# The second cross attention's first two front ends, made inside the coupled attention ahead of it

**Profile.** How to read it: one execution, slowest core, us unless ns; L and a number is a source line. 1 busy time by engine, 2 the same in 40 slices (tenths; PEclk the granted TensorE clock), 3 DMA queues, 4 the chain that set the end, 5 groups by cost and what they waited for, 6 DMA issues and landing times. The chain is left out here.

```text
span 2350.0 us, 47641 instructions
## 1 busy us (share of the span) xinstructions
PE 2131.9 (91%) x15487; PEld 1816.6 (77%) x15487; DVE 1666.7 (71%) x4138; ACT 1269.8 (54%) x2640; POOL 530.5 (23%) x455
## 2 busy tenths in 40 slices
PE   8789999977999997998699999789999999999996
PEld 5578788756999975665588787678888888888885
DVE  2467778775888865666477777677777767677667
ACT  3256666753677744666466667444444444444443
POOL 3200000033111052323100000013333333333333
PEclk9889999998999998999799999899999999999999
DMA  4066676422766631000466665233444444343443
GB/s 120 4 146 132 122 141 132 101 69 72 232 216 216 202 90 36 0 0 1 117 137 132 130 136 139 56 94 95 121 107 108 99 111 122 89 123 84 104 87 95
DMA packets 235961, 253.82 MB, mean 108 GB/s; under 512 B 61073, under 2 KB 227298, under 8 KB 235810
## 3 DMA queue, kind: packets, MB, share of 16 engines
q1 hardware_dynamic: 232258, 242.73, 41.9%
q0 software_dynamic: 3552, 9.18, 1.3%
HBM read 202.95 MB, written 41.55 MB: 104 GB/s over the span
## 5 line engine op out<-in xcount | busy, mean ns | idle before, releaser
L846 ACT ACTIVATE cross_pr<-cross_sc,cross_mn 112x375 f32<-112x375 f32 x512 | 307.8, 607 | 222.5 <-DVE cross_mn L942 219.9
L2514 POOL TENSOR_TENSOR switch_gl<-switch_gb,switch_gh 128x896 fp32r<-128x896 f32 (+1 forms) x124 | 259.0, 2089 | 545.1 <-ACT switch_gh L2710 545.1
L942 DVE CUSTOM_DVE_ANT_0 cross_sc<-cross_ps,cross_masked 112x375 f32<-112x375 f32 x512 | 271.6, 543 | 83.1 <-PE cross_ps L731 80.3
L739 PE MATMUL cross_ps<-all_ident,cross_pr 112*125 112x112 f32 x1536 | 255.3, 275 | 42.5 <-DVE cross_pt L949 41.7
L739 PEld LDWEIGHTS cross_ps<-all_ident,cross_pr 112*125 112x125 f32 x1536 | 232.6, 189 | 67.2 <-DVE cross_pt L949 38.5
L2778 DVE SCALAR_TENSOR_TENSOR switch_vt<-switch_ps,switch_chosen,switch_vt 128x128 f32<-128x128 f32 x448 | 126.2, 344 | 202.0 <-PE switch_ps L107 196.7
L731 PE MATMUL cross_ps<-cross_k,cross_q 96*112 96x376 f32 x512 | 212.9, 417 | 13.8 <-DMA cross_k<-cross_k_dram 11.1
L105 PE MATMUL switch_ps<-switch_gh,switch_ow 128*128 128x448 f32 x512 | 193.2, 377 | 18.7 <-POOL switch_gl L2514 14.7
L106 PE MATMUL switch_ps<-switch_gl,switch_ow 128*128 128x448 f32 x512 | 188.5, 368 | 0.0
L107 PE MATMUL switch_ps<-switch_gh,switch_ow 128*128 128x448 f32 x512 | 188.0, 367 | 0.0
L105 PE MATMUL switch_ps<-switch_vw,switchgates_xh 128*128 128x512 f32 x448 | 184.9, 413 | 2.5 <-ACT switch_vt L2689 2.5
(11 more groups left out here) (415 smaller groups left out, 5552.6 us busy)
## 6 DMA issues: line engine op xcount, KB each, us to landing
switch_gb<-switch_gt_rows SPq DMA_DIRECT2D x124, 448.0 KB, 4.8
experts_w_raw<-in_L_ffn_w_dram SPq DMA_DIRECT2D x42, 1024.0 KB, 5.4
cross_k<-cross_k_dram SPq DMA_DIRECT2D x96, 375.0 KB, 8.2
cross_k_dram<-cross_ks SPq DMA_DIRECT2D x32, 750.0 KB, 4.5
all_place<-in_ctx_dram SPq DMA_DIRECT2D x32, 375.0 KB
cross_q<-cross_q_dram SPq DMA_DIRECT2D x192, 56.0 KB, 4.4
all_place<-in_L_ffn_v_w_dram SPq DMA_DIRECT2D x16, 512.0 KB, 6.4
all_place<-in_L_ffn_o_w_dram SPq DMA_DIRECT2D x8, 1024.0 KB, 7.8
```

Of the source, the lines that this page charges most:

```text
L739: last = nc.tensor.transpose(ps[0:KP, TURNED + h % 2, t * T:(t + 1) * T], pr[:, h % NB, t * KP:(t + 1) * KP], ident[0:T, 0:T])
L846: nc.scalar.activation(pr[:, h % NB, :], sc[:, h % NB, :], ACT.Exp, bias=mn[parity][:, h:h + 1], scale=-1.0).then_inc(exped, 1)
L942: nc.vector.tensor_tensor_reduce(out=sc[:, h % NB, :], in0=ps[0:T, SCORES + h % 2, 0:S2], in1=mask_of[:], scale=-0.25, scalar=3e38, op0=AL ...
L2514: pool.tensor_tensor(gl[u % 2][:, experts, :], gb[buffer_of(u)][:, experts, :], gh[u % 2][:, experts, :].bitcast(F32), ALU.subtract).then_ ...
```

**Timings so far.**

| | before |
|---|---|
| time, median of three | 2355.05 us (2353.12 to 2357.45) |
| the profiled execution | 2351.92 us |
| its span on the core | 2350.0 us |
| mean granted TensorE clock | 0.967 |
| TensorE busy | 2131.9 us (91%) |
| VectorE busy | 1666.7 us (71%) |
| ScalarE busy | 1269.8 us (54%) |
| GpSimd busy | 530.5 us (23%) |

**Task.**

```python
x = _layernorm(x + _L1_attn_ref(x, ...))                       # coupled attention
# second cross attention, ctx_1024 is (16, 375, 256)
q = _to_heads(x @ W_q + b_q)
kv = ctx_1024 @ W_kv + b_kv
k, v = _to_heads(kv[..., :D]), _to_heads(kv[..., D:])
scores = jnp.einsum('bhqd,bhkd->bhqk', q, k) * (1.0 / np.sqrt(16))
scores = jnp.where(~mask_BxS2_bf1[:, None, None, :], -jnp.inf, scores)
A = jax.nn.softmax(scores, axis=-1)
y = jnp.einsum('bhqk,bhkd->bhqd', A, v)                        # heads are joined again
x = _layernorm(x + y @ W_o + b_o)
```

**Modification.** The front's tiles, semaphores and unit functions move into a class that is created before the coupled attention and outlives it; `pe_unit` is shown below, and `act_unit`, `dve_unit` and the `pool_` functions hold the statements that ScalarE's and VectorE's `front` and GpSimd's set-up had. For the first cross attention it is used as before. For the second, the thirteen early units run inside the coupled attention: unit 0 (C0) on TensorE at the end of its last batch but one, units 1 and 2 (C1, Q) in its last batch, and units 3 to 12 (two keys, three values, then C0, C1, Q and two keys of the second batch) among the steps of its tail, with their products in banks FRONT, SCORES and SCORES + 1. In the tail, TensorE now turns the columns of the last batch before the normed rows of the one before. The weights are split in the coupled attention's second batch; GpSimd zeroes the stacked tiles in its first two batches and the values in its last but one, and converts the first mask there. SyncE stores and stacks batch 0 and stores batch 1 at the end of its coupled list; batch 1 is stacked in the cross attention.

```diff
+class CrossFront:
...
+    EARLY = [(-1, u) for u in (C0, C1, Q, K0, K1)] + [(0, u) for u in range(UNITS)]
...
+    def sp_store(self, sp, b, parity, passed):
+
+        wait_apart(sp, passed, (self.f_dve, self.dve_count(b - 1, self.Q)))
+        wait_apart(sp, passed, (self.q_stacked, (b - 1) * self.Q_PARTS * 16))
+        sp.dma_start(self.q_dram[parity][:].rearrange("(c p) t -> p c t", p=P), self.qs[:].bitcast(F32))\
+            .then_inc(self.q_stored, 16)
+        wait_apart(sp, passed, (self.f_dve, self.dve_count(b - 1, self.K1)))
+        wait_apart(sp, passed, (self.k_stacked, (b - 1) * self.K_PARTS * 16))
+        sp.dma_start(self.k_dram[parity][:].rearrange("(c p) s -> p c s", p=P), self.ks[:].bitcast(F32))\
+            .then_inc(self.k_stored, 16)
...
+    def sp_first(self, sp):
+
+        if not self.mask_by_batch:
+            sp.dma_start(self.mask_raw[0][:], self.mask).then_inc(self.mask_loaded[0], 16)
+        else:
+            self.sp_load_mask(sp, 0, 0)
+            self.sp_load_mask(sp, 1, 1)
+        sp.wait_ge(self.stack_zero, 1)
+        self.sp_store(sp, 0, 0, None)
+        self.sp_stack(sp, 0)
+        self.sp_store(sp, 1, 1, None)
+
+    def sp_stack(self, sp, b):
+        self.sp_stack_queries(sp, b, b, None)
+        self.sp_stack_keys(sp, b, b, None)
+        self.sp_load_context(sp, b + 2, b)
...
+    def pe_unit(self, pe, g, parity, u, bank):
+
+        nc = self.nc
+        if u in (self.C0, self.C1):
+            c = u - self.C0
+            if u == self.C0:
+                pe.wait_ge(self.ctx_loaded[parity], (g + 1 - parity) * 8 + 16)
+            for t in range(KT):
+                last = nc.tensor.transpose(bank[:, t * KP:(t + 1) * KP],
+                                           self.cx_raw[parity][:, t, c * P:(c + 1) * P], self.ident[0:KP, 0:KP])
+        elif u in (self.V0, self.V1, self.V2):
+            t = u - self.V0
+            for k in range(DC):
+                last = split_product(nc, bank[0:KP, 0:D], [a[:, k, t * KP:(t + 1) * KP] for a in self.cx],
+                                     [a[:, k, :] for a in self.split[self.VW]], k == 0, k == DC - 1)
+        elif u == self.Q:
+            for m in range(DC):
+                for k in range(DC):
+                    last = nc.tensor.matmul(bank[:, m * T:(m + 1) * T],
+                                            self.w[self.QW][:, k, m * P:(m + 1) * P], self.xt[:, k, ds((g + 1) * T, T)],
+                                            start=k == 0, stop=k == DC - 1)
+        else:
+            if u == self.K0:
+                pe.wait_ge(self.f_dve, self.dve_count(g, self.C1))
+            for k in range(DC):
+                last = split_product(nc, bank[:, 0:self.KEYS],
+                                     [a[:, k, (u - self.K0) * P:(u - self.K0 + 1) * P] for a in self.split[self.KW]],
+                                     [a[:, k, :] for a in self.cx], k == 0, k == DC - 1)
+        last.then_inc(self.f_done, 1)
+
...
+        UNIT_BANK = [FRONT] * 3 + [SCORES, FRONT, SCORES + 1] * 4
...
+                if before < 2:
+                    f.pool_stacks(pool, b)
+                if isinstance(b, int) and b == B - 2:
+                    f.pool_values(pool)
+                    pool.wait_ge(f.mask_loaded[0], 16)
+                    f.pool_convert_mask(pool, 0)
+
+            f.pool_constants(pool)
...
+            def front(n):
+                g, parity, u, bank = front_unit(n)
+                if n == 0:
+                    pe.wait_ge(qj_ready, B)
+                    pe.wait_ge(f.w_low, 2)
+                    pe.wait_ge(f.cx_zero, 1)
+                if UNIT_BANK[n] != FRONT and units_before(n) == 0:
+                    pe.wait_ge(shifted, (B - 1) * G + 3 + UNIT_BANK[n] - SCORES)
+                wait(pe, f.f_dve, units_before(n))
+                f.pe_unit(pe, g, parity, u, bank)
...
+                if last:
+                    front(1)
...
+                if last:
+                    front(2)
+                if isinstance(b, int) and b == B - 2:
+                    front(0)
 
             over_batches(pe, steps)
             turn(B - 1, G - 1)
+            front(3)
             values(B - 1, 1, G - 2)
+            front(4)
             output(B - 2)
             values(B - 1, 1, G - 1)
+            front(5)
+            front(6)
+            turn_columns(B - 1)
+            front(7)
             turn_normed(B - 2)
-            turn_columns(B - 1)
             turn_tokens(B - 1)
+            front(8)
+            front(9)
             output(B - 1)
+            front(10)
+            front(11)
+            front(12)
             pe.wait_ge(xt_ready, B - 1)
             turn_normed(B - 1)
...
+            def front(n):
+                g, parity, u, bank = front_unit(n)
+                if u >= f.C0:
+                    f.act_unit(act, g, u, bank)
+
             def batch(b, parity, before, last):
+                if last:
+                    front(0)
...
+                if last:
+                    front(1)
...
+                if before == 1:
+                    act.wait_ge(f.w_loaded, 16 * 4)
+                    act.wait_ge(f.const_loaded, 16 * 6)
+                    for n in f.w_copied:
+                        f.act_weights(act, n, f.wraw[:, n].rearrange("p a b -> p (a b)"))
...
             evacuate(B - 1, G - 1)
+            front(2)
             copy_output(B - 2)
+            front(3)
+            front(4)
             copy_columns(B - 1)
             normalise(B - 2)
             copy_normed(B - 2)
             copy_output(B - 1)
+            front(8)
+            front(9)
+            front(10)
+            front(11)
             normalise(B - 1)
+            front(12)
             copy_normed(B - 1)
...
+                if before == 1:
+                    for n in f.split:
+                        f.dve_weights(dve, n, f.wraw[:, n].rearrange("p a b -> p (a b)"))
+                    dve.wait_ge(f.const_loaded, 16 * 6)
...
             ch = Chain(dve, chain, B * CHAIN - CHAIN)
+            front(2)
+            front(3)
+            front(4)
             statistics(B - 2, ch)
+            dve.wait_ge(f.v_zero, 1)
+            front(5)
+            front(6)
             divide(B - 1, ch)
+            front(7)
+            front(8)
+            front(9)
             statistics(B - 1, ch)
+            front(10)
+            front(11)
+            front(12)
...
+            if not made:
+                f.sp_first(sp)
+            f.sp_stack(sp, 1)
...
-            for u in (C0, C1, Q, K0, K1):
-                front(-1, 0, u)
-            for u in range(UNITS):
-                front(0, 0 if u in (V0, V1, V2) else 1, u)
+            if not made:
+                for g, u in f.EARLY:
+                    front(g, 1 if g == 0 and u >= C0 else 0, u)
             over_batches(pe, batch)
...
+            stage_cross_attention(nc, "cross1", front1, x, xt, ident, late, True)
```

More of the change, by code:

```diff
@@ L435, in stage_cross_attention @@
+def stage_cross_attention(nc, name, f, x, xt, ident, ahead, made):
     with Stage(nc, name) as s:
+        f.hand_over(s)
         QW, KW, VW, OW = range(4)
[L437 to L442, removed]
@@ L443, in stage_cross_attention @@
-        half = s.sb("half", [T, 1])
[L448 to L456, removed]
@@ L457, in stage_cross_attention @@
-        vv = [s.sb(f"v{b}", [KP, KT, H, 32]) for b in range(2)]
-        mask_raw = [s.sb(f"mask_raw{i}", [T, S2], U8 if mask_by_batch else I32) for i in range(2)]
-        masked = [s.sb(f"masked{i}", [T, S2]) for i in range(2)]
+        w, split, biases, wraw, w_loaded = f.w, f.split, f.biases, f.wraw, f.w_loaded
+        transposed, mask_by_batch, const_loaded = f.transposed, f.mask_by_batch, f.const_loaded
+        qk_bias, v_bias, o_bias = f.qk_bias, f.v_bias, f.o_bias
+        PAIR, KEYS = f.PAIR, f.KEYS
@@ L478, in stage_cross_attention @@
         dve_passed, sp_passed, pool_passed = s.sem("dve_passed"), s.sem("sp_passed"), s.sem("pool_passed")
[L479 to L484, removed]
+        w_turned, w_ready, w_low, cx_zero = f.w_turned, f.w_ready, f.w_low, f.cx_zero
+        const_ready, mask_ready, v_zero, mask_loaded = f.const_ready, f.mask_ready, f.v_zero, f.mask_loaded
+        f_done, f_act, f_dve, stack_zero = f.f_done, f.f_act, f.f_dve, f.stack_zero
+        q_stored, k_stored, q_stacked, k_stacked = f.q_stored, f.k_stored, f.q_stacked, f.k_stacked
         x_stored = s.sem("x_stored")
@@ L505, in stage_cross_attention @@
         VALUES_AT, VALUES_OF_LAST = {8: 0, 12: 1}, {0: 2, 4: 3}
-        Q_PARTS, K_PARTS = 6, 3
+        Q_PARTS, K_PARTS = f.Q_PARTS, f.K_PARTS
         block = s.block()
-        w_copied = [n for n in (KW, VW, QW, OW) if n in split or transposed[n]]
+        w_copied = f.w_copied
         def turned_count(n):
@@ L549, in wait_front_read @@
                 return
-            engine.wait_ge(f_dve, dve_count(g, u))
+            engine.wait_ge(f_dve, f.dve_count(g, u))
         def wait_turned_read(engine, b, h):
```

(124 more changed lines are left out.)

218 lines of the change are left out of this document (154 added, 64 removed).

**Predicted.** Latency was taken to bound the kernel: tail end 1127.9 plus 3.5 for the tail and 2 for barrier and first product gave first scores at 1133.4, 18.2 us earlier. Forecast 2337 us, range 2331 to 2344.

**Effect.** New time over old: 0.9916, so faster.

The change takes 2335.4 us (median of four, 2332.78 to 2336.01) where the kernel before takes 2354.09 (median of four): ratio 0.9916, 95% interval 0.9903 to 0.9928, or 18.7 us less. Forecast were 2337 us, 2331 to 2344.

What follows compares the result with a forecast made beforehand.

Steps and rivals of the forecast that it cites:

- the forecast sum: Last copy at 1127.9 plus 3.5 and 2 us puts the cross attention's first scores at 1133.4, 18.2 us earlier.
- latency and not an engine bounds the stretch: Coupled attention's tail to first scores: no engine full; TensorE busy 9.35 and VectorE 6.80 of 20 us.
- all of the front lay on the path: Between last copy and first scores, 23.7 us of barrier, weight split, thirteen units and two DRAM trips all delay the scores.
- the DRAM trip hides in the tail: Batch 0's keys, made early in the coupled attention's tail, land near its end; stacked keys took 7.7 us to first scores.
- the set-up belongs to the gain: Barrier and weight split counted in the 23.7 us before first scores, nearly all of which the change removes.
- the ten units of the tail cost TensorE 9 to 13 us and VectorE 5: Estimated work of ten early units in the coupled attention's tail, most of it fitting into waits.
- the tail grows by 3.5 us: Coupled attention's tail: pieces behind the last output and in front of the statistics stretch it by about 3.5 us.
- the hand-over costs 2 us: From the coupled attention's last copy to first scores, barrier and first product cost about 2 us.
- the weight split may take 1 us: Splitting weights in the coupled attention's second batch may cost one microsecond.
- fewer idle gaps may return 1 us by the clock: Around the tail, clock of 0.75 and 0.82 comes from idle gaps that shrink, perhaps returning a further microsecond.
- The rival, that the clock is a large part of the gain: Rival for 64 idle products: front after the barrier also speeds up, total falls 5 us or more; no chance given.
- The strongest way to the other side: Tail grows about 16 us as units and steps alternate, keys land 7.7 us later: about 2358 us; slower given 0.02.

**Why the prediction was right, and which term was mis-sized.**

The main cause of the 18.7 us is that the front of the cross attention's first batch, units and DRAM trip in one chain, no longer stands between the two attentions. Before, the first score product came 23.7 us after the coupled attention's last copy; with the change 2.76 us after it, while the coupled attention's tail itself grew from 14.48 to 14.73 us. The work got no smaller: TensorE's busy time went from 2131.9 to 2133.9 us. That the forecast sum, 18.2 us, lies so close to the measured 18.7 is in part luck: 3.25 us too much for the tail stand against 0.76 too little for the hand-over, 1.16 for the last batch, which the sum did not name, and 0.69 for the weight split, which it set against a gain by the clock.

- **That latency and not an engine bounds the stretch: right.** In the tail before, TensorE was busy 6.51 of 14.5 us, VectorE and ScalarE about 3.5 each. In the change it is 13.28 of 15 us for TensorE and 9.10 for VectorE, in a tail 0.25 us longer.
- **That all of the front lay on the path: right for batch 0, too broad for the rest.** Before, the path was set-up, batch 0's five units (8.5 us from the first product to the keys' store) and the trip through DRAM (12.1 us from there to the first score). The other eight units ran beside that path, nearly all of them during the trip. They had to move too, since hiding the trip uncovers them: with only those eight put back ahead of the first score, it came 9.71 us after the last copy in place of 2.76, and the kernel took 2342.97 us.
- **That the DRAM trip hides in the tail: right, and it is about half the gain.** With all units early but the load-back issued behind the barrier, the kernel took 2346.46 us and the first score waited 12.94 us for the keys. The Trainium skill ("DMA: Bandwidth & Descriptors", Rules for kernel authors) says to issue a transfer early, compute, and wait for it late, so that its fixed cost is overlapped; these runs agree, with 9.8 us more hand-over for the same transfer issued late.
- **That the set-up belongs to the gain: not shown by itself.** With weight split, zeroing and mask alone moved, the time was the same (ratio 1.0001, 0.9988 to 1.0013), although the first unit started 2.1 us sooner after the last copy. From the last turn to the first score only 0.7 us of it were left, and the early weight split cost as much. What the set-up is worth where the chain behind it moves as well was not tried.
- **That the ten units of the tail cost TensorE 9 to 13 us and VectorE 5: too much for TensorE.** Its busy time in the tail rose by 6.8 us (6.51 to 13.28), VectorE's by 5.6 (3.51 to 9.10). A key product was read as at most 0.33 us; at the lower clock each product of the kernel before's first key unit took 0.52 to 0.66, and at full clock consecutive ones overlap and start only 0.17 us apart (1120.28, 1120.45, 1120.62 in the change).
- **That the tail grows by 3.5 us: this is the term that was mis-sized most.** It grew by 0.25, and the last batch, which the sum did not name, by 1.16. The units do delay the tail: its first output product starts 3.43 us after the last turn in place of 1.46, and the variance of the last batch but one ends 6.56 us after it in place of 4.03, 2.5 us later. Two things give that back. The columns are now turned ahead of the normed rows and start 0.15 us after that variance; before, they stood behind the normed rows, which wait for a chain over GpSimd and ScalarE, and started 1.83 us after it: 1.7 us less. And TensorE is at full clock, so that the last output products took 1.12 us where it was 2.05 before; from the columns to the last copy the tail took 8.02 us, 8.62 before: 0.6 less. The swap was read from traces and not tried alone, but with eight units put back behind the barrier the same swap stood in a tail whose last output products ran at half clock (2.05 us): the variance ended at 6.55, the columns followed 0.15 us later, and the rest took 8.65 us, for a tail of 15.35. The clock was tried alone: the kernel before with 28 idle products in its tail had a granted clock of 1.00 there instead of 0.73, and its tail was 13.83 us, 0.65 shorter, in one execution.
- **That the hand-over costs 2 us: short by 0.8.** It is 2.76 us. The barrier now waits for SyncE's last store of keys as well (issued 0.6 us after the last copy's start): GpSimd's first step behind it comes 1.7 us after the last copy, and 0.9 us where that store stands behind the barrier. The stacked keys land last of all. With units in a single bank, where the keys were there before the barrier opened, the hand-over was 2.05 us.
- **That the weight split may take 1 us: right in kind,** 0.69 us in the coupled attention's second batch.
- **That fewer idle gaps may return 1 us by the clock: of that size at most.** The piece of the tail that a full clock shortens lost 0.6 us. The rival, that the clock is a large part of the gain, fell: 64 idle products held the clock at 1.00 in the tail and the kernel got slower, 2358.97 us, with the front behind the barrier no quicker, its own first products at 0.50 again.
- **The strongest way to the other side was units and steps waiting for each other in turn.** It does not happen with three banks. With all early units in one bank it does in part: the tail took 24.65 us and the kernel 2346.39, 9.9 us more in the tail than with three banks. Three banks are therefore a part of the gain: with one, about 7 of the 18.7 us were left (ratio 0.9970 to the kernel before). The Trainium skill ("PSUM — Partial Sum Buffer", Summary: rules for kernel authors) has the products go to a different bank while one is read; the traces agree, ScalarE's waits for key products being 8.7 us in all with one bank and 1.7 with three.

What stays open: the three parts of the tail's 0.25 us (2.5 more, 1.7 and 0.6 less) come from one execution each, and the same tail differed by 0.5 us between two executions; why one bank costs as much as it does, waits and a clock of 0.88 together; what a front at full clock behind the barrier would have given; and the 4.1 us that the profiled execution of the change lost before any early unit ran, which the medians do not show.

**What to carry to other kernels.**

Where one stage ends in a chain of small steps and the next begins with one, make the next stage's first inputs in the first one's waits, and take the whole chain, DRAM trip included: a part moved alone uncovers what ran beside it, 7.6 us here. Give the moved products banks of their own, so that they run ahead of their readers; here the tail was 9.9 us longer without. Look at what is left ahead of the first product: it was the barrier, and a transfer that landed some 0.7 us behind it.

**What the runs showed of the hardware.**

Products that a stage does not need can shorten it: with 28 idle ones the tail went from 14.48 to 13.83 us, the granted clock from 0.73 to 1.00 and the last output products from 2.05 to 1.05 us. Without idle products the same tail took 14.96 us in another execution, at 0.70. It needs waits to put them in; with 64 the tail was 19.09 us.

What a pause does to the level cannot be read from its length here. In the change TensorE had run at 1.00 up to the end of the tail, stood 3.15 us, and its next two score products took 0.94 us at a granted clock of 0.50, as long as they took in the kernel before after 5.19 us; where no pause stood ahead of them they took 0.50 us. After a pause of 3.47 us in both, six turns of the context took 0.83 us at 1.00 with 28 idle products ahead of it and 1.49 us at 0.50 with 64, and with 28 the level fell to 0.50 for the query products behind them.

The kernels' first products of the coupled attention, the same work in the same order, took 2.01 us at 1.00 in one execution and 3.73 at 0.50 in the other, so two single profiles can differ by 1.7 us in one such place.
